# Routing stage of a mixer and expert kernel: gate products with the tokens as the moving operand, positions as five wide products

**Profiler page.** One profiled execution on the slowest core, in us unless ns is written; L12 is line 12 of the kernel. 1 busy time (PEld: TensorE's weight loads), 2 busy tenths in 40 slices (PEclk: granted clock), 3 DMA queues, 4 the chain that ended last, 5 costly groups with the idle time before them and its releaser, 6 DMA issues. The chain is left out here.

```text
span 3041.5 us, 27992 instructions
## 1 busy us (share of the span) xinstructions
PE 2700.2 (89%) x6880; PEld 1244.5 (41%) x6880; DVE 2175.4 (72%) x2766; ACT 1458.0 (48%) x2543; POOL 2187.1 (72%) x1270
## 2 busy tenths in 40 slices
PE   7578988988988898898889889987779998999998
PEld 3233333333433333343333334333345555666443
DVE  2489888988878898897898889899624331222666
ACT  3346655755655575565556656655321111221433
POOL 0499988989988898998889999999704443000774
PEclk9799999999999999999999999998878999999999
DMA  3422501131140113114011311300044232887542
GB/s 117 156 100 80 198 25 52 32 133 45 49 141 25 52 32 133 47 47 141 32 46 32 132 56 42 122 31 25 4 188 177 98 115 91 272 270 241 180 128 84
DMA packets 130506, 301.81 MB, mean 99 GB/s; under 512 B 22849, under 2 KB 23105, under 8 KB 125857
## 3 DMA queue, kind: packets, MB, share of 16 engines
q1 hardware_dynamic: 96928, 243.61, 23.9%
q0 software_dynamic: 25088, 39.59, 3.8%
q10 hardware_dynamic: 8320, 16.78, 1.5%
HBM read 243.05 MB, written 101.19 MB: 113 GB/s over the span
## 5 line engine op out<-in xcount | busy, mean ns | idle before, releaser
L453 POOL TENSOR_TENSOR h_buf<-dtu,b_bc 128x1024 f32<-128x1024 f32 x512 | 1196.3, 2358 | 17.4 <-POOL dtu L443 7.7
L810 PE MATMUL y_p<-h_buf,ident 128*128 128x512 f32 x2048 | 1007.3, 625 | 97.6 <-POOL h_buf L466 93.4
L635 ACT ACTIVATE a_p<-dts,par 128x512 f32<-128x512 f32 x1024 | 662.9, 681 | 699.7 <-DVE h_buf L967 502.1
L810 PEld LDWEIGHTS y_p<-h_buf,ident 128*128 128x128 f32 x2048 | 398.7, 200 | 638.4 <-issue 453.9
L466 POOL TENSOR_TENSOR h_buf<-h_buf,c_bc 128x1024 f32<-128x1024 f32 x256 | 603.4, 2357 | 74.8 <-DVE h_buf L956 64.5
L956 DVE TENSOR_TENSOR_SCAN a_p<-a_p,state,h_buf 128x512 f32<-128x512 f32 x256 | 314.4, 1274 | 45.0 <-ACT a_p L635 36.8
L956 DVE TENSOR_TENSOR_SCAN h_buf<-a_p,state,h_buf 128x512 f32<-128x512 f32 x256 | 311.7, 1266 | 30.9 <-POOL h_buf L453 18.0
L956 DVE TENSOR_TENSOR_SCAN a_p<-a_p,h_buf 128x512 f32<-128x512 f32 x256 | 299.1, 1214 | 46.8 <-ACT a_p L635 41.5
L967 DVE TENSOR_TENSOR h_buf<-a_p,c_bc 128x1024 f32<-128x1024 f32 x256 | 311.7, 1217 | 3.3
L956 DVE TENSOR_TENSOR_SCAN h_buf<-a_p,h_buf 128x512 f32<-128x512 f32 x256 | 295.9, 1204 | 21.9 <-POOL h_buf L453 14.2
L750 PE MATMUL hid_p<-xnt,wp 128*128 128x512 f32 x512 | 255.1, 625 | 58.4 <-DVE edge L930 33.0
(11 more groups left out here) (165 smaller groups left out, 3147.0 us busy)
## 6 DMA issues: line engine op xcount, KB each, us to landing
b_bc<-bc_scratch SPq DMA_DIRECT2D x64, 512.0 KB, 6.9
c_bc<-bc_scratch SPq DMA_DIRECT2D x64, 512.0 KB, 6.8
we<-in_wexp SPq DMA_DIRECT2D x32, 1024.0 KB, 7.1
wp<-in_wpack SPq DMA_DIRECT2D x66, 256.0 KB, 2.7
wg<-in_wgate SPq DMA_DIRECT2D x64, 256.0 KB, 2.7
xe_scratch<-xft ACTq DMA_DIRECT2D x8, 2048.0 KB, 7.5
xe<-xe_scratch SPq DMA_DIRECT2D x32, 512.0 KB, 4.0
ye_scratch<-yo POOLq DMA_DIRECT2D x32, 512.0 KB, 7.4
```

The costliest lines, as they stand in the source:

```text
L453: nc.gpsimd.tensor_tensor(h_buf[:, g % RING], dtu[:, e % 2, :].unsqueeze(1).to_broadcast((P, GN, CH)), b_bc[:, g * GN:(g + 1) * GN, :], AL ...
L635: nc.scalar.activation(bank_of(g, k), dts[:, e % 2, :], ACT.Exp, scale=a_neg[:, e, n:n + 1]).then_inc(a_exp, 1)
L810: mm = nc.tensor.matmul(y_p[:], ident[:], h_buf[:, g % RING, k, :], start=False, stop=(g == NG - 1 and k == GN - 1))
```

**Timings so far.**

| what | value |
|---|---|
| time, median of 3 runs | 3041.68 us (3039.85 to 3045.01) |
| span of the profiled execution | 3041.5 us |
| PE busy | 2700.2 us (89%) |
| DVE busy | 2175.4 us (72%) |
| POOL busy | 2187.1 us (72%) |
| ACT busy | 1458.0 us (48%) |
| L1236, scatters (POOL), 128 of them | 127.2 us busy, 994 ns each |
| L1697 and L1711 (PE), last block, in the chain that ended last | 4% each |

**Reference program.**

```python
logits = flat @ gate_w.T                      # (4096, 512) @ (512, 32)
scores = jax.nn.sigmoid(logits)
topk_idx, topk_w = route_tokens(scores, bias_corr)   # groups of 4, best 4 of 8 groups, best 4 experts
e_flat = topk_idx.reshape(-1)
oh = jax.nn.one_hot(e_flat, E, dtype=jnp.int32)
pos = jnp.take_along_axis(jnp.cumsum(oh, axis=0) - 1, e_flat[:, None], axis=1)[:, 0]
valid = pos < CAP
xe = jnp.zeros((E, CAP, D), flat.dtype).at[e_flat, pos].set(flat[tok], mode='drop')
h = relu2(jnp.einsum('ecd,ehd->ech', xe, up_w))
ye = jnp.einsum('ech,edh->ecd', h, down_w)
# gathered by (e_flat, pos), weighted, summed over the four experts
shared = relu2(hidden_states @ shared_up_w.T) @ shared_down_w.T
```

**Modification.** The gate products are turned around: the gate weights (128 x 32) are the stationary operand and 512 tokens stream past, so that four products replace sixteen. The logits then lie as experts x tokens, ScalarE takes their exponential into `weight`, and four small transposes bring them back as tokens x experts into the same PSUM bank, from which VectorE's first step reads. The 14 narrow products of the positions become five of 160, 128, 96, 64 and 32 columns, over `chosen` with a fifth tile that stays zero. The turns move: they are counted in half steps (after each pair of up products and after each down product), and stand three half steps apart.

```diff
--- before.py
+++ after.py
@@ -59,7 +59,7 @@
 OUT_PARTS = {3: (0, 3), 4: (3, 6), 5: (6, 8)}
 
 EARLY = 4
-ROUTE_TURN = [2, 4, 6, 8, 10, 12, 14, 16]
+ROUTE_TURN = [3 * r + 3 for r in range(NCHUNK)]
 
 
 NE, NGRP, TOPG, TOPK, HID, HS, CAP, SCALE = 32, 8, 4, 4, 256, 1024, 256, 2.5
@@ -1126,7 +1126,7 @@
         bias_sb = sb("bias_sb", [P, NE])
         before = sb("before", [P, P])
         ones = sb("ones", [P, P])
-        score = sb("score", [P, 2, TT, NE])
+        score = sb("score", [P, TT, NE])
         biased = sb("biased", [P, TT, NE])
         cmp = sb("cmp", [P, TT, NGRP, NGRP])
         cmp2 = sb("cmp2", [P, TT, NGRP, NGRP])
@@ -1142,7 +1142,8 @@
         gsum = sb("gsum", [P, TT, NGRP])
         one_hot = sb("one_hot", [P, TT, TOPK, NE])
         picked = sb("picked", [P, TT, TOPK, NE])
-        chosen = sb("chosen", [P, TT, NE])
+        chosen = sb("chosen", [P, TT + 1, NE])
+        weight = sb("weight", [NE, CH])
         wtmp = sb("wtmp", [P, TT, TOPK])
         valid = sb("valid", [P, TT, TOPK])
         iota_i = sb("iota_i", [P, NE], I32)
@@ -1167,6 +1168,7 @@
         t_down = sem("shared_down_a")
         a_out = sem("shared_kept")
         t_gate = sem("gate_done")
+        t_turn = sem("gate_turned")
         a_ge = sem("gate_exp")
         v_r = sem("route_steps")
         t_pos = sem("pos_counted")
@@ -1243,23 +1245,27 @@
         def _(pe):
             def logits(r):
                 pe.wait_ge(s_xfr, 16 * (r + 1))
-                pe.wait_ge(a_ge, r)
+                if r > 0:
+                    pe.wait_ge(v_r, R * (r - 1) + 1)
+                for k in range(KH):
+                    mm = nc.tensor.matmul(logit_p[0:NE, :].rearrange("p (i t) -> p i t", i=TT), gate_sb[:, k, :],
+                                          xfr[:, :, k * P:(k + 1) * P], start=(k == 0), stop=(k == KH - 1))
+                mm.then_inc(t_gate, 1)
+
+            def turn_logits(r):
+                pe.wait_ge(a_ge, r + 1)
                 for j in range(TT):
-                    for k in range(KH):
-                        mm = nc.tensor.matmul(logit_p[:, j * NE:(j + 1) * NE], xfr[:, j, k * P:(k + 1) * P],
-                                              gate_sb[:, k, :], start=(k == 0), stop=(k == KH - 1))
-                mm.then_inc(t_gate, 1)
+                    mm = nc.tensor.transpose(logit_p[:, j * NE:(j + 1) * NE], weight[:, j * P:(j + 1) * P],
+                                             ident[0:NE, 0:NE])
+                mm.then_inc(t_turn, 1)
 
             def count_positions(r):
 
                 pe.wait_ge(v_r, R * r + R_CHOSEN)
-                for j in range(TT):
-                    for i in range(j + 1):
-                        nc.tensor.matmul(pos_p[:, j * NE:(j + 1) * NE], (before if i == j else ones)[:],
-                                         chosen[:, i, :], start=(i == 0), stop=(i == j))
-                for i in range(TT):
-                    mm = nc.tensor.matmul(pos_p[:, TT * NE:(TT + 1) * NE], ones[:], chosen[:, i, :],
-                                          start=(i == 0), stop=(i == TT - 1))
+                for d in range(TT + 1):
+                    mm = nc.tensor.matmul(pos_p[:, d * NE:(TT + 1) * NE], (ones if d else before)[:],
+                                          chosen[:, 0:TT + 1 - d, :].rearrange("p j e -> p (j e)"),
+                                          start=(d == 0), stop=(d == TT))
                 mm.then_inc(t_pos, 1)
 
             def up(c, m):
@@ -1290,19 +1296,29 @@
             pe.wait_ge(g_setup, 7)
             logits(0)
             pe.wait_ge(s_shared, 32)
-            half = 0
+            passed = [0]
+
+            def between():
+
+                for r in range(NCHUNK):
+                    if passed[0] == (ROUTE_TURN[r - 1] + 1 if r else 0):
+                        turn_logits(r)
+                for r in range(NCHUNK):
+                    if passed[0] == ROUTE_TURN[r]:
+                        count_positions(r)
+                        if r + 1 < NCHUNK:
+                            logits(r + 1)
+                passed[0] += 1
+
             for c in range(EARLY + 1):
                 for j in range(TT):
                     if c < EARLY:
                         up(c, 2 * j)
                         up(c, 2 * j + 1)
+                        between()
                     if c > 0:
                         down(c - 1, j)
-                    for r in range(NCHUNK):
-                        if ROUTE_TURN[r] == c * TT + j:
-                            count_positions(r)
-                            if r + 1 < NCHUNK:
-                                logits(r + 1)
+                        between()
 
         @block.scalar
         def _(act):
@@ -1311,9 +1327,8 @@
             def gate_exp(r):
                 act.wait_ge(t_gate, r + 1)
 
-                act.wait_ge(v_r, R * max(r - 1, 0))
-                nc.scalar.activation(score[:, r % 2], logit_p[:, 0:TT * NE].rearrange("p (j e) -> p j e", j=TT), ACT.Exp,
-                                     scale=-1.0).then_inc(a_ge, 1)
+                act.wait_ge(t_turn, r)
+                nc.scalar.activation(weight[:], logit_p[0:NE, :], ACT.Exp, scale=-1.0).then_inc(a_ge, 1)
 
             def relu_squared(c, j):
                 if j == 0:
@@ -1334,28 +1349,37 @@
                 nc.scalar.copy(shared[:, n, :], down_p[n % 3][:]).then_inc(a_out, 1)
 
             gate_exp(0)
+            passed = [0]
+
+            def between():
+
+                for r in range(NCHUNK - 1):
+                    if passed[0] == ROUTE_TURN[r]:
+                        gate_exp(r + 1)
+                passed[0] += 1
+
             for c in range(EARLY + 1):
                 for j in range(TT):
                     if c < EARLY:
                         relu_squared(c, j)
+                        between()
                     if c > 0:
                         keep_down(c - 1, j)
-                    for r in range(NCHUNK - 1):
-                        if ROUTE_TURN[r] == c * TT + j:
-                            gate_exp(r + 1)
+                        between()
 
         @block.vector
         def _(dve):
             V = nc.vector
             V.memset(base[:], 0.0).then_inc(v_setup, 1)
-            dve.wait_ge(v_setup, 1)
+            V.memset(chosen[:], 0.0).then_inc(v_setup, 1)
+            dve.wait_ge(v_setup, 2)
             dve.wait_ge(g_setup, 7)
             dve.wait_ge(s_gate, 32)
 
             def route(r):
 
                 made = [0]
-                scores = score[:, r % 2]
+                scores = score[:]
 
                 def step(ins, needed=True):
 
@@ -1373,8 +1397,9 @@
                 def flat(a):
                     return a.rearrange("p j k e -> p (j k) e")
 
-                dve.wait_ge(a_ge, r + 1)
-                step(V.tensor_scalar(scores, scores, 1.0, None, ALU.add))
+                dve.wait_ge(t_turn, r + 1)
+                step(V.tensor_scalar(scores, logit_p[:, 0:TT * NE].rearrange("p (j e) -> p j e", j=TT), 1.0, None,
+                                     ALU.add))
                 step(V.reciprocal(scores, scores))
                 step(V.tensor_tensor(biased[:], scores, bias_sb[:].unsqueeze(1).to_broadcast((P, TT, NE)),
                                      ALU.add))
@@ -1418,7 +1443,7 @@
                 idx = idx_f[:].rearrange("p j k -> p (j k)")
                 step(V.tensor_tensor(flat(one_hot[:]), iota_f[:].unsqueeze(1).to_broadcast((P, TT * TOPK, NE)),
                                      idx.unsqueeze(2).to_broadcast((P, TT * TOPK, NE)), ALU.is_equal))
-                step(V.tensor_reduce(chosen[:], one_hot[:].rearrange("p j k e -> p j e k"), AX.X, ALU.add))
+                step(V.tensor_reduce(chosen[:, 0:TT, :], one_hot[:].rearrange("p j k e -> p j e k"), AX.X, ALU.add))
                 part(4)
 
                 step(V.tensor_tensor(picked[:], one_hot[:], over_k(scores), ALU.mult))
```

More of the change, by code:

```diff
@@ L1065, in tail @@
             s_xe = [sem(f"expert_rows{i}_loaded") for i in range(Expert.NW)]
-            route_tokens(nc, hold, banks, keep_w, keep_slot, sup, sdown, shared, xfc, hsh, s_xfc, we, xe, s_we, s_xe,
+            route_tokens(nc, hold, banks, ident, keep_w, keep_slot, sup, sdown, shared, xfc, hsh, s_xfc, we, xe, s_we, s_xe,
                          sup_t, sdown_t, gate_t, bias_bc, wexp, xe_d, xf_d, xft_d)
@@ L1110, in load_columns, with route_tokens @@
                   ).then_inc(s_xfc[c % 2], 16)
-def route_tokens(nc, hold, banks, keep_w, keep_slot, sup, sdown, shared, xfc, hsh, s_xfc, we, xe, s_we, s_xe,
+def route_tokens(nc, hold, banks, ident, keep_w, keep_slot, sup, sdown, shared, xfc, hsh, s_xfc, we, xe, s_we, s_xe,
                  sup_t, sdown_t, gate_t, bias_bc, wexp, xe_d, xf_d, xft_d):
```

**After the run.** Change in run time: -1.5%.

| | before | after |
|---|---|---|
| time, median of 4 runs each | 3043.35 us (3039.85 to 3050.34) | 2999.18 us (2995.89 to 3001.9) |
| ratio to before | | 0.9852 (95% interval 0.9831 to 0.9872) |
| span of the profiled execution | 3041.5 us | 3000.3 us |
| PE busy | 2700.2 us | 2660.9 us |
| first shared product to first product of the experts | 304.67 us | 261.96 us |

The last two lines of the table are differences of starts in the timelines of PE (2249.28, 2553.95 and 3041.5 before; 2251.71, 2513.67 and 3000.3 after). The routing block became 42.7 us shorter, and what follows it takes within 1 us what it took. The span shrank by 41.2 us only, because the block begins 2.4 us later in this execution.

The account below looks back on a forecast made before the run. TensorE was taken to bound the routing stage: seven turns 35 us, the last one 1.5 us, hidden idle time 6.5 us, in all about 43 us, so 2998 us, range 2988 to 3020.

Parts of the forecast that it names:

- The clock stays up, since the narrow work shrinks: Routing turns on TensorE: narrow work falls from 7.3 us to 1.1 us with wide work behind; otherwise about 20 us lost.
- The price of a fall: Wide piece behind each routing turn: takes 9.76 us, 2.81 us more, as its first microseconds have a granted clock of 0.50.
- A turn costs 5.1 us instead of 10.1 us: Routing turn on TensorE: positions 1.1 us, gate product 3.5 us, four transposes about 0.45 us; seven turns give 35 us.
- The gate product's share: Gate products in each routing turn: half a piece, 3.5 us, where they took 4.29 us.
- The scatter chain is hidden, 6.5 us more: End of routing: seven pieces (48 us) behind the last turn hide the chain; of 8.6 us idle perhaps 2 us stay.
- VectorE is no obstacle: Choosing experts on VectorE: needs 9.3 us from first step to chosen experts, and two pieces (13.9 us) are given.
- The way to a slower kernel: Loads of gate columns: turns stay near 37.5 us apart, first 7 us later, last scatters about 20 us later; 3062 us; slower 0.04.
- the rest: The last routing turn on TensorE: gives 1.5 us beside the 35 us of the seven turns.

**Why the prediction was right, and where a step of it was off.**

**The main cause.** The kernel went from 3043.35 to 2999.18 us because the routing block, from the first shared product to the first product of the experts, took 262.0 instead of 304.7 us. Of these 42.7 us about 24 us are TensorE's clock, 7.5 us are idle time that became hidden, and of the remaining 11 us about 10 are products saved. (A piece is the wide work between two turns, sixteen records of 512 columns; a turn is the routing work between two pieces, the positions of one chunk and the gate products of the next; and a lowered clock is the granted clock at 0.50, 1.2 of 2.4 GHz.) The clock part is shown by a kernel with every product of before and the positions at their old places, in which only the gate products stood one piece of wide work behind the positions instead of right behind them: 3020.72 us against 3043.6 us, the granted clock at 1.00 from the first count of positions to the last instead of 0.90, the block 22.2 us shorter in spite of a new wait of 2.15 us, so 24.3 us for the clock. The idle time before the experts fell from 8.59 to 1.12 us. The 11 us are what is left: 42.7 - 24.3 - 7.5. They come from the positions alone, which save 1.87 us in each of seven turns and 1.97 us in the last (3.04 against 1.17 us, 3.05 against 1.08 us), 15 us; the turned gate products and their transposes take about 5 us of that back. Another 1 us is the clock at the start of the block, which rose a little earlier, as it did in the kernel with every product kept.

**"The clock stays up, since the narrow work shrinks."** Right, and it was the largest term. Before, 28 and 32 narrow records in a row brought the granted clock to 0.50 in each of the seven turns, with PE busy all along, and the wide piece behind them took 9.76 us instead of 7.03 us. The price of a fall had been put at 2.81 us a turn, about 20 us in all. That term was too small: the last microseconds of the gate products ran slow too, and gate products and piece together took 3.44 us more than at full clock, 24 us in seven turns. After the change the positions take 1.17 us and the gate products stream 512 columns; the clock stays at 1.00 through the block. Taking the new products alone, with the old places, gave 3008.54 us against 3043.6 us and a clock of 1.00. The rule behind it is less simple than "long narrow stretch": with wide positions but narrow gate products right behind them (4.65 us in a row) the clock fell in five of seven turns. With the two cut apart at the new places, gate products of 3.5 us still lowered it in three turns of a kernel with narrow positions and in five of one with wide positions, yet in none of the kernel with the old places. Nor do the runs separate the few columns of a narrow product from its weight loads: each record loads weights, so the narrow stretches also load them far more often (PEld busy 2.00 of 2.00 us, in wide pieces about 0.9). The Trainium skill, page "TensorE: Matmul & The Clock Gate", section "HAM oscillation — how this bites in real kernels", tells of a clock that goes back to its low level when the array idles in a wait for DMA. Here the trace shows the same fall with no idle time in the rows, under 32-column products back to back (PE busy 2.00 of 2.00 us), so busy time is no sign of a clock that will stay. The Trainium skill, the same page, section "What's actually happening", says that the window of the chip's activity monitor runs freely and is not set to the kernel's start. That would fit equal stretches with unequal outcomes; no run here shows it directly, and what decides a single turn stays open.

**"A turn costs 5.1 us instead of 10.1 us."** Measured 5.37 against 10.05 us, with 6.87 us for a piece by its starts, where 6.95 us had been taken. The positions were forecast at 1.1 us and took 1.17 us, the gate products 3.5 and 3.55 us. The transposes were taken as 0.45 us; they stand 0.36 us by themselves, but the wide piece ahead of them takes 0.20 us more and the one behind 0.10 us more, 0.66 us in all. Of these, 0.08 us stands at a wide piece behind gate products without transposes too (6.95 instead of 6.87 us). So seven turns gave 32.8 us instead of 35 us.

**The gate product's share was put down to the wrong cause.** The sum let the gate products fall from 4.29 to 3.5 us as a saving of the four wide products, apart from the clock. In the kernel with all products kept and the clock at 1.00 the sixteen narrow ones took 3.50 us. Turning the product around thus saves TensorE nothing by itself; the 0.8 us a turn were slow clock, and the transposes are an added cost. In a kernel with wide positions and narrow gate products apart, a turn without a fallen clock cost 4.73 us, less than the 5.37 us of the changed kernel, but five of its seven turns had a fallen clock, and its block took 268.3 us against 262.0. What the turned product buys is work that doesn't lower the clock. How much that is worth in the time is not clear: the kernel with narrow gate products apart took 3001.73 us (ratio 0.987, 0.9853 to 0.9886), the changed one 2999.18 us (0.9852, 0.9831 to 0.9872).

**"The scatter chain is hidden, 6.5 us more."** Right, and 1 us better: idle time 1.12 us instead of the 2 us assumed, 7.5 us gained. Moving the turns alone, with all products of before, took the idle time to 1.09 us and the block from 304.7 to 295.8 us (3032.21 against 3043.6 us). With the new products at the old places the idle time stayed, 8.62 us for the experts' rows. The last positions of the changed kernel are counted at 2463.2 us, the scatters are issued by 2488.6 us, and PE works until 2512.6 us.

**"VectorE is no obstacle."** Right: 9.2 us from the scores to the chosen experts, and after the steps that need no positions VectorE still waits 3.29 us for PE's count.

**The way to a slower kernel,** gate columns queuing behind rows whose buffer comes free late so that turns keep their old spacing: it did not come up. The turns are 25.98 us apart and PE idles nowhere between them. The order of SyncE's loads can cost time, though by another way than was feared: in the kernel with the gate products moved back by one piece PE waited 2.15 us for the shared columns, once. Their load was issued at 2415.47 us, right behind that of the gate columns (2415.05 us), whose one buffer comes free with the gate products, and these now ended later, at 2414.9 us.

**The sum of the forecast.** 32.8 us for seven turns, 7.5 us of idle time and 2.4 us from the first pieces and the last turn make the 42.7 us; 43 us had been forecast, with three small misses against each other (2 us too much for the turns, 1 us too little for the idle time, and 1.5 instead of 2.4 us for the rest; of the 2.4 us, about 1 us is the clock that rose earlier at the start of the block, which no term of the forecast held). The forecast time of 2998 us stands 1 us from the measured one. A match that close is luck: the four runs of the changed kernel spread from 2995.89 to 3001.9 us.

**What to carry to other kernels.**

Before counting instructions saved, look at the granted clock in two-microsecond windows behind every run of small matmuls: here the slow clock cost 3.4 us a turn, most of it in the wide products behind, and the narrow positions cost 1.9 us a turn by being small. Wide moving operands, or wide work between two narrow runs, can give the clock back. Order alone gave 23 us of the 44 us in one arrangement and 29 us in another, but in the second the clock still fell in three of seven turns. With positions and gate products both wide it fell in none of the fourteen turns of two kernels. And place the last producer of a long chain (here sixteen scatters and a load, 29 us) early enough that the bound engine has more work left than the chain is long.

**What the runs showed of the hardware that was not expected.**

- The clock of TensorE falls to half under back-to-back products of 32 columns without any idle time: granted 1.00, 0.76, 0.50 in three successive windows of 2 us in which PE is busy throughout.
- The same narrow stretch has different outcomes in one execution: 3.57 us of gate products behind 1.08 us of positions, followed by a piece of 8.81 us in one turn and of 7.11 us in the next.
- A fall has one of two prices. In the 27 turns with a fallen clock, of five kernels, gate products and the piece behind them took either about 1.7 us (10 turns) or 3.3 to 3.4 us (17 turns) longer than at full clock. Which of the two it is, and whether the clock falls at all, is not explained by the length of the narrow stretch.
- At full clock sixteen products with 32 moving columns and four with 512 take the same time, 3.50 and 3.55 us for the same 512 tokens.
- Four small transposes between wide pieces cost 0.36 us themselves and about 0.2 us at their borders.
